# First layer: a head's two key halves on the two row halves of the matmul array, queries copied across by DMA, 512-column projections in the score slots

## What was changed

- A step is now 128 queries of both heads of a pair, one score tile for each.
- The keys of a pair are projected in two items of 512 columns: the first half of the keys with the even head on partitions 0 to 63, the second half, by weights whose columns are turned, with the odd head there. So a head's first key half lies on its own row half and its second key half on the other.
- A score tile is six matmuls of 64 rows and 512 columns: three for the first key half on one row half of the array, three for the second on the other, in turn, each half into its own PSUM bank.
- The queries are projected in two items of 512 columns; a DMA copies them to the other row half (`q_other`).
- The projections are 4 items for a pair (16 in a batch) instead of 4 pieces for a head (32 in a batch); each is copied by one ScalarE and one VectorE instruction of 128x512. The copies `k_hi_again` go.
- The weights in DRAM get four more chunks (the turned keys), written once at the start; 12 instead of 8 weight loads in a batch.

```diff
+        def in_pairs(g, h, part):
+
+
+            pair = both[:, g % 2, 2 * (h // 2):2 * (h // 2) + 2, part]
+            return pair.rearrange("p a (k e d) -> p a k e d", k=KT, e=2)[:, :, :, h % 2]
+
...
+                for pair in range(2):
+                    for e in range(2):
+                        turned_k = scratch[:, W_K_TURNED + 2 * g + pair].rearrange("p a (k e d) -> p (a k) e d", k=KT, e=2)
+                        k = f(both[:, g % 2, 2 * pair + 1]).rearrange("p a (k e d) -> p (a k) e d", k=KT, e=2)
+                        sp.dma_start(turned_k[:, :, 1 - e], k[:, :, e]).then_inc(turned_stored, 16)
 
...
+        def items_at(s, last):
+
+            if s >= STEPS:
                 return []
-            return [(HEADS, 2 * (s - U)), (HEADS, 2 * (s - U) + 1)]
+            g, t = s // JT, s % JT
+            if t == (1 if g + 1 < PAIRS else 0):
+                return [(g, Q1)]
+            if g + 1 < PAIRS:
+                return {3: [(g + 1, K0)], 4: [(g + 1, K1)], 6: [(g + 1, Q0)]}.get(t, [])
+            if last:
+                return []
+            return {5: [(PAIRS, K0)], 6: [(PAIRS, K1)], 7: [(PAIRS, Q0)]}.get(t, [])
 
...
+            def copy_q(r, b, g, n):
+
+                sp.wait_ge(dve_released, item_lo_done(r, b, g, n))
+                for own, other in ((slice(0, HD), slice(HD, P)), (slice(HD, P), slice(0, HD))):
+                    sp.dma_start(f(q_other[own, :, cols_of(n)]), f(q_own[other, :, cols_of(n)])
+                                 ).then_inc(q_copied[n % 2], 16)
+
...
+            def project(r, b, g, n):
+
+                if first_item(b, g, n):
+                    if n == Q0:
+                        pe.wait_ge(act_released, 1)
+                        pe.wait_ge(dve_released, 1)
+                else:
+                    r.wait_free(pe, act_released, dve_released, b, ("QK", g, n))
+                if n != Q1:
+                    e = 3 * g + (0, 1, 2)[n]
+                    pe.wait_ge(qk_loaded[e % 2], b * (8 * LOADS) + 16 * (e // 2 + 1))
+                at = item_slot(r, b, g, n)
+                w = w_qk[:, (3 * g + min(n, 2)) % 2]
                 for kt in range(KT):
-                    if h % HEADS == 0 and i == 0:
-                        pe.wait_ge(norm.lo_done, (b + (h // HEADS)) * KT + (kt + 1))
-                    mm = three(nc, slot[:, at, 0:QU], w_qk[:, h % 2, 0, kt], w_qk[:, h % 2, 1, kt],
-                               n_hi[:, kt, cols], n_lo[:, kt, cols], kt == 0, kt == KT - 1)
+                    if g % PAIRS == 0 and n == K0:
+                        pe.wait_ge(norm.lo_done, (b + g // PAIRS) * KT + (kt + 1))
+                    mm = three(nc, slot[:, at, 0:HALF], w[:, 0, kt], w[:, 1, kt],
+                               n_hi[:, kt, cols_of(n)], n_lo[:, kt, cols_of(n)], kt == 0, kt == KT - 1)
                 mm.then_inc(slot_full, 1)
 
-            pe.wait_ge(zeroed, 1)
-            for i in range(UNITS):
-                project_qk(ring, 0, 0, i)
+            for n in (K0, K1, Q0):
+                project(ring, 0, 0, n)
 
...
-                def scores(u, t):
-
-                    h = u // UNITS
-                    at = (u % UNITS) * QU + t * P
-                    r.wait_free(pe, act_released, dve_released, b, ("S", u, t))
-                    if u == 0 and t == 0:
-                        pe.wait_ge(act_released, r.act_before(b))
-                        pe.wait_ge(dve_released, r.dve_before(b))
-                    elif u % UNITS == 0 and t == 0:
-                        pe.wait_ge(act_released, r.act_done(b, ("QK", h, UNITS - 1)))
-                        pe.wait_ge(dve_released, r.dve_done(b, ("QK", h, UNITS - 1)))
-                    if u % UNITS == 0 and t == 0:
-                        pe.wait_ge(k_hi_twice, b * U + (UNITS * h + UNITS))
-                    for half in range(2):
-                        cols = slice(half * HALF, (half + 1) * HALF)
-                        out = slot[:, r.slot(("S", u, t)), cols]
-                        nc.tensor.matmul(out, q_st[:, h % 2, at:at + P], k_hi[:, h % 2, cols], start=True, stop=False)
-                        mm = nc.tensor.matmul(out, q_st[:, h % 2, at:at + P], k_lo[:, h % 2, cols],
-                                              start=False, stop=True)
+                def scores(s, e):
+
+                    g, t = s // JT, s % JT
+                    qs = slice(t * P, (t + 1) * P)
+                    r.wait_free(pe, act_released, dve_released, b, ("S", s, e))
+                    if t == 0 and e == 0:
+                        pe.wait_ge(dve_released, item_lo_done(r, b, g, K1))
+                    if t % TURNS == 0 and e == 0:
+                        pe.wait_ge(q_copied[t // TURNS], b * (COPIES * PAIRS) + COPIES * (g + 1))
+                    own, other = (slice(HD, P), slice(0, HD)) if e else (slice(0, HD), slice(HD, P))
+                    at = r.slot(("S", s, e))
+                    first, second = slot[:, at, 0:HALF], slot[:, at, HALF:2 * HALF]
+                    for n, (part, k) in enumerate(((0, k_hi), (0, k_lo), (1, k_hi))):
+                        nc.tensor.matmul(first, q_own[own, part, qs], k[own, g % 2, 0], start=(n == 0), stop=(n == 2))
+                        mm = nc.tensor.matmul(second, q_other[other, part, qs], k[other, g % 2, 1],
+                                              start=(n == 0), stop=(n == 2))
                     mm.then_inc(slot_full, 1)
 
-                def turn_item(u, a):
-
...
-            def qk_hi(r, b, h, i):
-                at = r.slot(("QK", h, i)) if h else i % 2
-                act.wait_ge(slot_full, r.full(b, ("QK", h, i)) if h else i + 1)
-                cols = slice(i * QU, (i + 1) * QU)
-                nc.scalar.activation(q_st[0:HD, h % 2, cols], slot[0:HD, at, 0:QU], ACT.Copy, scale=SCALE
-                                     ).then_inc(q_hi_ready, 1)
-                nc.scalar.activation(k_hi[HD:P, h % 2, cols], slot[HD:P, at, 0:QU], ACT.Copy).then_inc(act_released, 1)
-
-            def k_hi_again(r, b, h, i):
-
-                cols = slice(i * QU, (i + 1) * QU)
-                act.wait_ge(act_released, r.act_done(b, ("QK", h, i)) if h else i + 1)
-                nc.scalar.activation(k_hi[0:HD, h % 2, cols], f(k_hi[HD:P, h % 2, cols]), ACT.Copy).then_inc(k_hi_twice, 1)
-
-            for i in range(UNITS):
-                qk_hi(ring, 0, 0, i)
-                k_hi_again(ring, 0, 0, i)
+            def item_hi(r, b, g, n):
+                act.wait_ge(slot_full, item_full(r, b, g, n))
+                out, scale = (k_hi[:, g % 2, n % 2], 1.0) if n < Q0 else (q_own[:, 0, cols_of(n)], SCALE)
+                nc.scalar.activation(out, slot[:, item_slot(r, b, g, n), 0:HALF], ACT.Copy, scale=scale
+                                     ).then_inc(act_released, 1)
+
+            for n in (K0, K1, Q0):
+                item_hi(ring, 0, 0, n)
 
...
-            def qk_lo(r, b, h, i):
-                at = r.slot(("QK", h, i)) if h else i % 2
-                dve.wait_ge(q_hi_ready, b * U + (UNITS * h + i + 1))
-                cols = slice(i * QU, (i + 1) * QU)
-                nc.vector.scalar_tensor_tensor(q_st[HD:P, h % 2, cols], slot[0:HD, at, 0:QU], SCALE,
-                                               f(q_st[0:HD, h % 2, cols]), ALU.mult, ALU.subtract)
-                dve.wait_ge(act_released, r.act_done(b, ("QK", h, i)) if h else i + 1)
-                nc.vector.tensor_tensor(k_lo[0:HD, h % 2, cols], slot[HD:P, at, 0:QU], f(k_hi[HD:P, h % 2, cols]),
-                                        ALU.subtract).then_inc(dve_released, 1)
-
-            for i in range(UNITS):
-                qk_lo(ring, 0, 0, i)
+            def item_lo(r, b, g, n):
+                dve.wait_ge(act_released, item_hi_done(r, b, g, n))
+                src = slot[:, item_slot(r, b, g, n), 0:HALF]
+                if n < Q0:
+                    mm = nc.vector.tensor_tensor(k_lo[:, g % 2, n % 2], src, f(k_hi[:, g % 2, n % 2]), ALU.subtract)
+                else:
+                    mm = nc.vector.scalar_tensor_tensor(q_own[:, 1, cols_of(n)], src, SCALE, f(q_own[:, 0, cols_of(n)]),
+                                                        ALU.mult, ALU.subtract)
+                mm.then_inc(dve_released, 1)
+
+            for n in (K0, K1, Q0):
+                item_lo(ring, 0, 0, n)
 
...
```

More of the change, by code:

```diff
@@ L198, in hi @@
                     act.wait_ge(stored[g % 2], 16 * (g // 2))
-                nc.scalar.activation(both[:, g % 2, :, 0, :], raw[:, g % 2], ACT.Copy).then_inc(hi_done, 1)
+                    if g // 2 == 1:
+                        act.wait_ge(turned_stored, 64 * PAIR_GROUPS)
+                if g >= PAIR_GROUPS:
+                    nc.scalar.activation(both[:, g % 2, :, 0, :], raw[:, g % 2], ACT.Copy).then_inc(hi_done, 1)
+                    return
+                for h in range(4):
+                    done = nc.scalar.activation(in_pairs(g, h, 0), of_head(g, h), ACT.Copy)
+                done.then_inc(hi_done, 1)
             hi(0)
```

(120 more changed lines are left out.)

328 lines of the change are left out of this document (163 added, 165 removed).

## The computation

```python
def layer0(x):                       # x: (8, 512, 32*32) after flattening, float32
    n = group_norm(x, groups=32) * gn_w + gn_b
    q, k, v = split(einsum('dc,bcn->bdn', qkv_w, n).reshape(B, 8, 3*64, N), 3, axis=2)
    attn = softmax(einsum('bhcn,bhcm->bhnm', q, k) / sqrt(512), axis=-1)     # 8 heads of 64, 1024 x 1024
    o = einsum('bhnm,bhcm->bhcn', attn, v).reshape(B, 512, N)
    return einsum('dc,bcn->bdn', out_w, o) + out_b + x

def layer1(x):                       # one head of 512 channels; the change leaves it alone
    h = group_norm(x, groups=32) * gn_scale + gn_bias
    q, k, v = wq @ h + bq, wk @ h + bk, wv @ h + bv
    attn = softmax(einsum('bci,bcj->bij', q, k) * 512 ** -0.5, axis=2)
    return x + wp @ einsum('bcj,bij->bci', v, attn) + bp
```

## The kernel as it stood

| | |
|---|---|
| time, median of 3 runs (lowest to highest) | 3733.59 us (3724.5 to 3735.59) |
| the profiled execution's own time | 3744.86 us |
| its span | 3743.0 us |
| granted TensorE clock, mean | 0.984 |
| PE busy | 3520.5 us, 94% |
| DVE busy | 2233.3 us, 60% |
| ACT busy | 2027.5 us, 54% |
| POOL busy | 993.7 us, 27% |
| score matmuls, 128x512, high keys / low keys | 1024 of 419 ns / 1024 of 396 ns |
| projection matmuls, 128x256 | 3 x 1024 of 281 to 293 ns |
| ACT copy of a 128x512 PSUM tile | 592 ns |
| DVE low part of a 128x512 PSUM tile | 685 ns |
| PE `slot` waiting for ACT `probs`, in all | 29.8 us (scores) and 23.9 us (projections) |
| PE `turn` waiting for DVE `pt_lo`, in all | 38.7 us |

### Profiler output for the unedited kernel

One profiled execution on the slowest core, in us unless ns is written; L12 is line 12 of the kernel. 1 busy time (PEld: TensorE's weight loads), 2 busy tenths in 40 slices (PEclk: granted clock), 3 DMA queues, 4 the chain that ended last, 5 costly groups with the idle time before them and its releaser, 6 DMA issues. The chain is left out here.

```text
span 3743.0 us, 65284 instructions
## 1 busy us (share of the span) xinstructions
PE 3520.5 (94%) x22656; PEld 3088.2 (83%) x22656; DVE 2233.3 (60%) x3810; ACT 2027.5 (54%) x3921; POOL 993.7 (27%) x820
## 2 busy tenths in 40 slices
PE   6999999999899899999999999979999999999999
PEld 4888788788788788878878878868888898988888
DVE  3687588487478568658748748853444434444342
ACT  2688488388488568758848848842221222212211
POOL 1234144134233323413413423330110101101100
PEclk8999999999999999999999999999999999999999
DMA  6111211301210311121131131021211212111101
GB/s 261 55 35 46 91 39 38 107 30 35 91 52 30 103 41 35 49 94 35 40 103 34 31 100 42 24 102 35 68 46 57 69 34 68 51 63 62 52 23 34
DMA packets 83097, 224.85 MB, mean 60 GB/s; under 512 B 6592, under 2 KB 39488, under 8 KB 80960
## 3 DMA queue, kind: packets, MB, share of 16 engines
q1 hardware_dynamic: 82752, 220.38, 17.6%
HBM read 176.31 MB, written 44.04 MB: 59 GB/s over the span
## 5 line engine op out<-in xcount | busy, mean ns | idle before, releaser
L922 POOL TENSOR_SCALAR probs<-probs,inverse 128x1024 f32<-128x1024 f32 x512 | 577.5, 1128 | 1307.0 <-DVE inverse L851 1303.9
L750 ACT ACTIVATE probs<-slot,neg_max 128x1024 f32<-128x1024 f32 x512 | 571.1, 1115 | 447.9 <-DVE neg_max L845 443.5
L855 DVE TENSOR_TENSOR pt_lo<-turn,pt_hi 128x512 fp32r<-128x512 f32 x1024 | 691.5, 685 | 92.2 <-ACT pt_hi L756 89.2
L640 PE MATMUL turn<-tables,probs 128*128 128x128 f32 x4096 | 629.5, 276 | 39.4 <-DVE pt_lo L855 38.7
L845 DVE TENSOR_REDUCE neg_max<-slot 128x1 f32<-128x1024 f32 x512 | 622.8, 1216 | 28.2 <-PE slot L397 14.3
L756 ACT ACTIVATE pt_hi<-turn 128x512 fp32r<-128x512 f32 x1024 | 590.1, 592 | 28.1 <-PE turn L640 18.5
L640 PEld LDWEIGHTS turn<-tables,probs 128*128 128x128 f32 x4096 | 470.3, 140 | 162.3 <-DVE pt_lo L855 77.2
L655 PE MATMUL mix<-pt_hi,vt 128*128 128x256 f32 x2048 | 494.7, 323 | 0.2 <-DVE pt_lo L855 0.2
L628 PE MATMUL slot<-k_hi,q_st 128*128 128x512 f32 x1024 | 429.5, 419 | 59.2 <-ACT probs L750 29.8
L655 PE MATMUL mix<-pt_lo,vt 128*128 128x256 f32 x2048 | 410.2, 282 | 0.0
L629 PE MATMUL slot<-k_lo,q_st 128*128 128x512 f32 x1024 | 405.1, 396 | 0.0
(11 more groups left out here) (135 smaller groups left out, 6973.1 us busy)
## 6 DMA issues: line engine op xcount, KB each, us to landing
x_in<-x SPq DMA_DIRECT2D x120, 512.0 KB, 3.7
w_qk<-w_split_dram SPq DMA_DIRECT2D x64, 512.0 KB, 3.6
w_vo<-w_split_dram SPq DMA_DIRECT2D x64, 512.0 KB, 4.9
probs<-x SPq DMA_DIRECT2D x32, 512.0 KB, 4.3
x<-probs SPq DMA_DIRECT2D x32, 512.0 KB, 5.9
y<-x SPq DMA_DIRECT2D x32, 512.0 KB, 4.1
out<-y SPq DMA_DIRECT2D x32, 512.0 KB, 2.9
w_split_dram<-w_split SPq DMA_DIRECT2D x4, 2048.0 KB, 11.0
```

The source lines that it names most:

```text
L640: mm = nc.tensor.transpose(turn[:, a % 2, jj, t * P:(t + 1) * P], probs[:, (TILES * u + t) % TILES_KEPT, (2 * a + jj) * P:(2 * a + jj + 1) ...
L750: nc.scalar.activation(probs[:, k, :], slot[:, r.slot(("S", u, t)), :], ACT.Exp, bias=neg_max[:, k:k + 1], accum_out=total[:, k:k + 1]).th ...
L855: nc.vector.tensor_tensor(pt_lo[:, a], turn[:, a % 2], f(pt_hi[:, a]), ALU.subtract).then_inc(turn_lo, 1)
L922: nc.gpsimd.tensor_scalar(probs[:, k, :], probs[:, k, :], inverse[:, k:k + 1], 1.0, ALU.mult, ALU.mult).then_inc(probs_ready, 1)
```

## A guess before measuring

The prediction took TensorE, VectorE and ScalarE, all nearly full and waiting on each other, to bound the first layer's loop. Saving 0.5 us in each of 256 steps, 128 us, took 3734 to about 3606 us, range 3535 to 3740.

## Measured

Change in run time: +0.74%.

| kernel | median us | lowest to highest | ratio to the kernel before, 95% interval |
|---|---|---|---|
| before (the runs beside it) | 3736.90 | 3724.5 to 3745.07 | |
| changed | 3764.66 | 3758.54 to 3768.1 | 1.0074 [1.0054, 1.0094] |

The change makes the kernel 28 us slower, 0.74%, where 128 us less was forecast. The page of the changed kernel, in part: the busy times, then groups by line (shape, count, busy us, mean ns, idle before and its releaser).

The account below looks back on a forecast made before the run.

Parts of the forecast that it names:

- Three side-by-side starts instead of four: TensorE, first-layer score tile: six half-row matmuls cost three starts, 0.69 us for 0.92; 0.46 us saved per two-tile step.
- the way feared most: First-layer score tiles: row halves run one after the other, 1.38 us a tile, ending near 3900 us; slower given 0.17.
- The sum: First-layer loop: 0.5 us saved in each of 256 steps, 128 us in all.
- A projection in a lump of 2.8 us: First-layer loop: a projection holds TensorE for 2.8 us, with two steps or more to land; counted as nothing.
- ScalarE 0.9 us and VectorE 0.5 us less in a step: First-layer copies: VectorE's two of 0.42 us become half of 0.69, ScalarE's three of about 0.4 half of 0.59.
- Loads and copies, counted as nothing: First layer: more weight loads, and two DMA query copies ahead of each group of score tiles; no time counted.

## Afterwards

### Why the prediction was wrong

The prediction counted half a microsecond less for TensorE, VectorE and ScalarE in each of 256 steps of the first layer, and nothing for the start. The outcome, 3765 us for 3737, has this cause: **the steady loop gained nothing (303.7 us from batch to batch, 303.6 before), because every score tile's trip from full-array to 64-row matmuls and back cost TensorE 0.34 us, more than the 0.23 it saved (without these trips the kernel was 58 us faster), and because the 512-column projections made its steps uneven (spread out, 38 us faster); and the first value projection starts 18 us later (114.6 us against 96.8), which is most of the 28 us.**

- *Three side-by-side starts instead of four, 0.23 us less for a tile.* The pairs do run side by side, 0.00 to 0.01 us apart and 0.24 us from one to the next, so the way feared most, halves one after the other, didn't happen. The Trainium skill, "TensorE: Matmul & The Clock Gate", section "The mechanism", has matmuls on different row groups run together; this trace agrees. The sum failed in what stands round the tile. From the matmuls of the product with the values ahead of a tile to those behind it is 1.63 us, where it was 1.54 and should have become 1.31. With the same tile built of three full-array matmuls (the scores then aren't the reference's) it was 1.29 us. So a trip to 64 rows and back costs 0.34 us, more than the 0.23 that it saves, and the stretch grew by 0.09 us where it should have shrunk by 0.23. The kernel before, with nothing changed but two matmuls of each tile on 64 rows, which run beside nothing, took 5.4% more, 3934 us: there the starts were 0.43 us apart for 0.23, and each weight load started with its own matmul and not with the one ahead of it.
- *Where that is paid.* With the full-array tiles alone the changed kernel took 3701 us, 58 us less by the ratios. Most steps that hold a projection went from about 8.5 to 7.8 us; those without stayed at 6.25 to 6.9.
- *A projection in a lump of 2.8 us, counted as nothing.* This was named and priced at zero, and it was the second failure. The mean of a stretch (42 us busy in 50) hid that the balance is struck step by step. In steps with a lump TensorE is full (8.5 us), and the spared work of the other two is no use; in steps without, TensorE waits in its exchange with the other two, and the step takes 6.25 to 6.7 us, with or without the cost of the row halves in it. Cut into 256-column items, one in nearly every step, the changed kernel ran even steps of 7.18 us and took 3722 us, 38 us less. Both edits together gave 3654 us, 111 us less than the changed kernel, so the two losses add up.
- *ScalarE 0.9 us and VectorE 0.5 us less in a step.* Right in size: over the kernel their busy time fell by 204 and 132 us. It was worth nothing in a loop whose limit was TensorE in one step and the exchange between the engines in the next. With both losses out it was: the typical eight steps took 55.7 us for 60.4 before, 0.6 less a step, where the sum had 0.5. The sum counted that for all 256 steps, and this was too much: the first eight of a batch, which also hold the value projections, gained only 1.4 us together, and a batch took 289.6 us for 302.1, 12.5 less and not 16. With the first value projection at 120.0 us for 97.9 this made the kernel 83 us faster than the one before, not 128.
- *Loads and copies, counted as nothing.* In the loop that held: TensorE waited for copied queries once in the whole kernel, for 6.2 us, and that was ahead of the first score tile. At the start it failed. The weights' stage ends at 87.6 us for 78.6, and in it ScalarE's third copy of weights to their high part waits for the stores of the turned keys (SyncE's queue is held for 19.0 and 11.5 us) and starts at 46.3 us for 31.3; then three 512-column projections and one copy of the queries stand ahead of the first score tile, which comes 22.8 us after the stage instead of 14.4. Stored in whole pieces, the turned keys gave back 3.8 us of the stage; what it would take without them wasn't run.

### What to carry to other kernels

Before packing a matmul into row halves, count how often the stream goes from the full array to part of it and back; each trip costs here 0.34 to 0.36 us, so a tile of three pairs, which saves 0.23, is too short to pay for one. By these figures, as an estimate, two such tiles in a row would save 0.46 us for one trip; no run here tried it. When work is gathered into larger pieces in a pipeline of three nearly full engines, work out each engine's load for each step and not for the mean. What runs once at the start counts in full.

### What the hardware showed that was not expected

- With 64-row and 128-row matmuls in turn, 512-column matmuls started 0.43 us apart, with equal rows 0.23. A weight load started together with its own matmul there, 0.43 us behind the start of the matmul ahead; with equal rows it started within 0.01 us of the start of the matmul ahead and ran under it. The Trainium skill, "TensorE: Matmul & The Clock Gate", section "The mechanism", says in one sentence that a load is pulled ahead when its rows don't conflict or when it goes to the background weights, and in another that it overlaps only when the row group differs. With the second the traces don't agree: full-array loads run under full-array matmuls throughout (load at 1110.61, last score matmul from 1110.60, in the changed kernel with full-array tiles), and those of a row half under matmuls on the same half. Where the overlap was lost, loads and matmuls changed between 128 rows and 64 of them, which are different row groups too. Whether the change of size does it, or that the rows are partly the same, no run here tells apart. The measurement decides.
- DMAs in pieces of 256 bytes held SyncE's queue for 19.0 us for four of them, where two whole ones took 0.9 us to issue, yet all this moved the end of the stage by only 3.8 us.
